# The second attention's query projection as two half-length products on the two column halves of TensorE

## The diff under test

The projection writes its 64 values for the second half of the sequence on partitions 64 to 127 and for the first half on 0 to 63, as two products of 256 columns each. ScalarE and VectorE make the high and low parts from these halves (three copies of 256 columns and one of 512 in place of three of 512; two subtractions of 256 in place of one of 512), and the score products for the maxima are paired as blocks 0 with 2 and 1 with 3, as q3 and q4 now hold different halves.

```diff
+HS = S // 2
...
# ScalarE, keys(n)
-                    until(act, q_r, n + 1)
-                    act.activation(q4[R:2 * R, :], ap[R:2 * R, 1, :], ACT.Copy).then_inc(q4_r, 1)
-                    act.activation(q3[0:R, :], ap[0:R, 1, :], ACT.Copy).then_inc(q3_r, 1)
-                    act.activation(q2[0:R, :], ap[0:R, 1, :], ACT.Copy).then_inc(q2_r, 1)
+                    until(act, q_r, 2 * n + 2)
+                    act.activation(q4[R:2 * R, HS:], ap[R:2 * R, 1, HS:], ACT.Copy).then_inc(q4_r, 1)
+                    act.activation(q3[0:R, HS:], ap[R:2 * R, 1, HS:], ACT.Copy).then_inc(q3_r, 1)
+                    act.activation(q3[0:R, 0:HS], ap[0:R, 1, 0:HS], ACT.Copy).then_inc(q3_r, 1)
+                    until(act, q3_r, 2 * n + 2)
+                    act.activation(q2[0:R, :], q3[0:R, :].bitcast(F32), ACT.Copy).then_inc(q2_r, 1)
...
# VectorE, rotate(n)
-                    until(dve, q_r, n)
+                    until(dve, q_r, 2 * n)
...
# VectorE, keys(n)
-                    dve.tensor_tensor(q2[R:2 * R, :], ap[R:2 * R, 1, :], q4[R:2 * R, :].bitcast(F32),
+                    until(dve, q3_r, 2 * n + 1)
+                    dve.tensor_tensor(q2[R:2 * R, HS:], ap[R:2 * R, 1, HS:], q4[R:2 * R, HS:].bitcast(F32),
                                       ALU.subtract).then_inc(qlo_r, 1)
+                    until(dve, q3_r, 2 * n + 2)
+                    dve.tensor_tensor(q2[R:2 * R, 0:HS], ap[0:R, 1, 0:HS], q3[0:R, 0:HS].bitcast(F32),
+                                      ALU.subtract).then_inc(qlo_r, 1)
...
# VectorE, step
-                    for j in range(SJ):
-                        until(dve, smax_r, SJ * n + j + 1)
+                    for i, j in enumerate((0, 2, 1, 3)):
+                        until(dve, smax_r, SJ * n + i + 1)
...
# TensorE, keys(n, b, parity)
-                        mm = pe.matmul(ap[:, 1, :], wqr[parity][:, c, :], q[:, c, :], start=(c == 0),
-                                       stop=(c == QC - 1))
-                    mm.then_inc(q_r, 1)
+                        made = [pe.matmul(ap[half * R:(half + 1) * R, 1, half * HS:(half + 1) * HS],
+                                          wqr[parity][:, c, half * R:(half + 1) * R],
+                                          q[:, c, half * HS:(half + 1) * HS], start=(c == 0), stop=(c == QC - 1))
+                                for half in (0, 1)]
+                    for mm in made:
+                        mm.then_inc(q_r, 1)
...
# TensorE, step: qlo_r and q3_r are waited for at 2 * n + 2
-                    for j in range(0, SJ, 2):
+                    for j in (0, 1):
                         pe.matmul(ap[:, j, :], q3[0:R, j * P:(j + 1) * P], k2[0:R, :], start=True,
                                   stop=True).then_inc(smax_r, 1)
-                        pe.matmul(ap[:, j + 1, :], q4[R:2 * R, (j + 1) * P:(j + 2) * P], k2[R:2 * R, :], start=True,
+                        pe.matmul(ap[:, j + 2, :], q4[R:2 * R, (j + 2) * P:(j + 3) * P], k2[R:2 * R, :], start=True,
                                   stop=True).then_inc(smax_r, 1)
```

More of the change, by code:

```diff
@@ L1684, in step @@
                     until(pe, klo_r, n + 1)
-                    until(pe, qlo_r, n + 1)
+                    until(pe, qlo_r, 2 * n + 2)
                     if b == 0:
                         until(pe, vlo_r, h + 1)
-                    until(pe, q3_r, n + 1)
+                    until(pe, q3_r, 2 * n + 2)
                     until(pe, q2_r, n + 1)
-                    for j in range(0, SJ, 2):
+                    for j in (0, 1):
                         pe.matmul(ap[:, j, :], q3[0:R, j * P:(j + 1) * P], k2[0:R, :], start=True,
                                   stop=True).then_inc(smax_r, 1)
-                        pe.matmul(ap[:, j + 1, :], q4[R:2 * R, (j + 1) * P:(j + 2) * P], k2[R:2 * R, :], start=True,
+                        pe.matmul(ap[:, j + 2, :], q4[R:2 * R, (j + 2) * P:(j + 3) * P], k2[R:2 * R, :], start=True,
                                   stop=True).then_inc(smax_r, 1)
```

## The computation

```python
q_hk = (hidden_q @ Wq.T).reshape(Bv, Sv, H, K)
q_big = jnp.einsum('bshk,hkq->bshq', q_hk, w_kc_q)        # 384 per head
q_big = _apply_rope(q_big, sin_q[None, :, None, :], cos_q[None, :, None, :])
kv_r = _apply_rope(kv_c, sin_k[None], cos_k[None])
q_r = jnp.einsum('bshq,hqr->bhsr', q_big, W_qr)           # 384 -> 64: the query projection
k_r = jnp.einsum('bld,hdr->bhlr', kv_r, W_kr)
scores = jnp.einsum('bhsr,bhlr->bhsl', q_r, k_r)
attn = jax.nn.softmax(scores, axis=-1)
ctx_c = jnp.einsum('bhsl,bld->bhsd', attn, kv_r)
ctx_lat = jnp.einsum('bhsd,hkd->bhsk', ctx_c, w_kc_kv)
return ctx_lat.transpose(0, 2, 1, 3).reshape(Bv, Sv, H * K) @ Wo.T
```

## Where the time went without the edit

| What | Before |
|---|---|
| time, median of 3 runs | 2718.76 us (2714.97 to 2720.74) |
| the profiled execution: time, span | 2718.9 us, 2716.8 us |
| mean granted TensorE clock | 0.926 |
| PE busy over the span | 2322.8 us (85%) |
| VectorE, ScalarE, GpSimd busy | 1516.2, 1180.1, 1224.5 us |
| query projection (L1674), 384 matmul records | 175.5 us, mean 593 ns |

### One profiled run, no edit

The page is one execution under the profiler, slowest core; times in us unless marked ns, Lnnn a source line. Parts: engine busy times, 40 slices in busy tenths (PEclk is TensorE's granted clock), DMA queues, the critical chain, the costliest instruction groups (busy, mean ns, idle before and its releaser), DMA issues. The chain is left out here.

```text
span 2716.8 us, 47249 instructions
## 1 busy us (share of the span) xinstructions
PE 2322.8 (85%) x11148; PEld 1756.5 (65%) x11149; DVE 1516.2 (56%) x2981; ACT 1180.1 (43%) x2092; POOL 1224.5 (45%) x1158
## 2 busy tenths in 40 slices
PE   5530999999999549999999999999999995499997
PEld 3330888888888436666666666666666664498997
DVE  5642544544545355656666666666666663534774
ACT  4320555555555334444444444444444443223553
POOL 1775344434444334444444444444445442075665
PEclk8655999999999769999999999999999996599998
DMA  3578788888888630000000000000000003236875
GB/s 135 226 285 301 183 189 186 190 185 186 188 184 184 145 124 1 16 17 16 16 16 16 0 16 16 16 16 16 16 16 0 16 1 132 90 70 175 241 240 138
DMA packets 132222, 285.38 MB, mean 105 GB/s; under 512 B 35216, under 2 KB 39696, under 8 KB 129936
## 3 DMA queue, kind: packets, MB, share of 16 engines
q0 software_dynamic: 43360, 101.25, 18.3%
q1 hardware_dynamic: 80112, 143.75, 16.3%
q10 hardware_dynamic: 8640, 39.33, 4.4%
HBM read 168.82 MB, written 115.43 MB: 105 GB/s over the span
## 5 line engine op out<-in xcount | busy, mean ns | idle before, releaser
L1513 POOL TENSOR_TENSOR X<-X,s_pT 128x512 f32<-128x512 f32 x256 | 323.0, 1297 | 520.0 <-ACT s_pT L1556 520.0
L779 POOL DMA_INDIRECT sum_a<-e_y,e_sidx x146 | 229.3, 1570 | 368.4 <-ACT e_y L824 352.1
L1717 PE MATMUL s_b<-s_pT,kv 128*128 128x512 f32 x512 | 231.4, 595 | 0.0
L1618 DVE TENSOR_REDUCE s_top<-s_a 128x1 f32<-128x512 f32 x256 | 159.0, 683 | 102.4 <-PE s_a L1691 72.6
L936 PE MATMUL e_gu<-e_gw,e_x_hi 128*128 (+1 forms) x584 | 211.3, 362 | 0.0
L888 DVE TENSOR_TENSOR e_hT_lo<-e_ht,e_hT_hi 128x256 fp32r<-128x256 f32 x146 | 62.0, 425 | 255.2 <-ACT e_hT_hi L819 255.2
L937 PE MATMUL e_gu<-e_gw,e_x_hi 128*128 (+1 forms) x584 | 198.0, 339 | 0.0
L938 PE MATMUL e_gu<-e_gw,e_x_lo 128*128 (+1 forms) x584 | 197.8, 339 | 0.0
L1674 PE MATMUL s_a<-s_q,s_wqr 128*128 128x512 f32 x384 | 175.5, 593 | 3.2 <-DVE s_q L1595 1.8
L824 ACT ACTIVATE e_y<-e_dn,e_meta 128x512 f32 (+1 forms) x146 | 100.5, 688 | 172.6 <-PE e_dn L948 157.6
L1509 POOL TENSOR_TENSOR s_s<-s_s,s_pT 128x512 f32<-128x512 f32 x128 | 163.2, 1275 | 22.3 <-POOL s_s L1505 10.0
(11 more groups left out here) (367 smaller groups left out, 6469.0 us busy)
## 6 DMA issues: line engine op xcount, KB each, us to landing
e_x<-slots SPq DMA_DIRECT2D x147, 256.0 KB
f_raw_gu<-in_gu_b SPq DMA_DIRECT2D x17, 1408.0 KB, 6.3
e_raw_gu<-in_gu_a ACTq DMA_DIRECT2D x30, 768.0 KB, 5.2
e_raw_dn<-in_dn_a ACTq DMA_DIRECT2D x30, 512.0 KB, 4.8
f_raw_dn<-in_dn_b SPq DMA_DIRECT2D x17, 768.0 KB, 9.4
slots<-a_pad SPq DMA_DIRECT2D x33, 280.0 KB, 4.8
t_acc<-sum_a SPq DMA_DIRECT2D x8, 1024.0 KB
s_raw<-in_heads SPq DMA_DIRECT2D x16, 512.0 KB
```

Of the source, the lines that this page charges most:

```text
L779: pool.indirect_dma_start(out=accs[s], out_offset=bass.IndirectOffsetOnAxis(ap=sidx[:, s:s + 1], axis=0), in_=y[:, s, :], in_offset=None, ...
L1513: pool.tensor_tensor(rows, rows, y[:, j, :], ALU.add).then_inc(x_r, 1)
L1618: dve.tensor_reduce(top[:, j:j + 1], ap[:, j, :], AX_X, ALU.max).then_inc(top_r, 1)
L1717: mm = pe.matmul(bp[:, 0, :], kv[:, SJ * b + j, :], pT[:, j, :], start=(j == 0), stop=(j == SJ - 1))
```

## Timing with the edit

Faster: a run takes 1.2% less time than it did.

The changed kernel takes 2687.57 us (median of 4 runs, 2686.79 to 2688.19) against 2719.02 us for the kernel before, 31.45 us less. The ratio is 0.9882, with a 95% interval of 0.987 to 0.9894.

The account below looks back on a forecast made before the run. It took TensorE to bound nearly everything in the second attention. Gains of 48 x 0.3 and 15 x 0.9 us summed to 28 us, giving 2691 us, between 2670 and 2714.

Parts of the forecast that it names:

- The projection's own time: Query projection in the second attention: two 256-column halves run beside each other, staggered, so 2.74 us becomes some 1.5 us.
- The cap by VectorE: In three steps of four, VectorE's third chunk and c_lo come late, so only 0.3 us comes through, 48 times.
- The step that ends a head: Every fourth step: TensorE reaches the projection late and c_lo is ready, so about 0.9 us comes through, 15 times.
- ScalarE's copies: Copies of the projection's halves: about as long as before, three short ones for two of 0.59, with 0.9 us slack.
- The switches of array shape: Around the projection on TensorE: two more switches, about 0.2 us together, sized from the row-split pairs.
- The rival: Projection halves do not overlap: 2.74 us stays, 0.3 us is added to each of 64 steps, about 2738 us; slower 0.09.

## Review

### Why the prediction was right in its mechanism and sum, and wrong in some of its terms

**The main cause.** The kernel gains 31.45 us, 1.2%, because the two 64-column halves of the projection run beside each other on TensorE. With both halves put on the same columns, all else nearly equal, twelve passes took 2.80 us instead of 1.51, and the kernel 2746.85 us instead of 2687.57. With the full-width projection put back and the rest of the change kept it took 2727.90 us, slower than the kernel before (2720.82 beside it). Between the first and the last of the 64 steps the trace with the full-width projection put back has 1233.40 us, so the projection alone is worth 35.6 us (1197.79 with it) and the rest of the change, the new copies, subtractions and score pairs, costs 4.6 us (1228.80 before). The Trainium skill's page "TensorEngine Tiling (Array Packing)", in its section on key properties under "Tiling Modes", says that different tiles can load weights and multiply in parallel; these runs agree, with 2.80 against 1.51 us.

**The projection's own time: right.** The forecast was some 1.5 us in place of 2.74, from the reasoning that the two fp32 passes of one half stay in sequence and the halves overlap staggered. Measured: 1.51 us where nothing is waited for. The trace bears out the order too: a pass of one half starts 0.006 us after that of the other, so nearly together, and after the first pair one pair follows the other every 0.22 us. On the same columns the single passes follow each other every 0.22 us.

**The cap by VectorE: right in kind, somewhat too strong.** The forecast let only 0.3 us of each of 48 common steps through, because VectorE gives the third rotated chunk and the low part of the context (c_lo), which the output product needs, late. Inside the loop over two heads 35 of these steps gained 0.38 us each. The cap is shown by leaving work out: with the third chunk's rotation left out of both kernels the common step fell from 19.25 to 18.32 us, 0.93 us, and the distance of the whole grew from 31.45 to 53.7 us. Of the two it is the third chunk that caps: the first weight load of the output product follows the start of the last projection pass by 0.31 us both in the changed kernel, where c_lo ended 0.12 us before that load, and with the rotation left out, where it ended 1.42 us before.

The 48 steps are not alike, as the forecast took them. Seven, ahead of a pass's end, gained only 0.11 us each: with the full-width projection put back they are 0.28 us longer than before, so the rest of the change takes most of the gain there. Six stand behind the loop, where VectorE starts the third chunk's last operation about 0.3 us earlier after ScalarE's copy c_hi. Five of them went from about 19.0 to about 18.2 us. The sixth, the last step of all, became 1.40 us shorter, but it is as short with the full-width projection put back, so that is not the projection's doing. Over the 48 common steps the gain was about 20 us against 14.4 forecast, and 3.7 of the 5.2 us beyond it come from the six behind the loop.

**The step that ends a head: right for nine of fifteen.** The forecast was 0.9 us in each of 15 such steps. Nine gained 0.92 to 0.97 us (20.11 to 19.17 us inside a pass), since TensorE comes late to the projection there and VectorE has the third chunk ready. The other six, which end a pass of the loop over two heads and go back to its start, gained only about 0.5 us (0.32 to 0.78), from 20.69 to 20.99 us down to 20.19 to 20.43. The mean of the 15 was 0.76 us, 11.4 us in all against 13.5 forecast. This was the failed step: it took all steps that end a head as alike, and put the rest of the change at nothing, as ScalarE's copies would take about as long as before. With the full-width projection put back and the rest kept, the six are 0.58 us longer than before on the mean, so the rest takes back about half of the 1.08 us that the projection brings there. The timeline at such a pass end, VectorE and TensorE's transposes of the maxima before, and then the same with the first approximate score product after:

```profile
1486.99 0.69 DVE L1612 TENSOR_TENSOR s_q<-s_a,s_q 64x512 fp32r<-64x512 f32 x1 [0.82 <-ACT s_q L1534]
...
1490.19 2.48 DVE L1618 TENSOR_REDUCE s_top<-s_a 128x1 f32<-128x512 f32 x4 [2.50 <-PE s_a L1693]
...
1492.82 0.60 PE L1705 MATMUL s_b<-ident,s_top 128*1 128x128 f32 x4 [0.94 <-DVE s_top L1618]
```

```profile
1479.03 0.42 DVE L1619 TENSOR_TENSOR s_q<-s_a,s_q 64x256 fp32r<-64x256 f32 x1
...
1480.29 0.50 PE L1701 MATMUL s_a<-s_k,s_q 64*128 64x512 f32 x1
...
1482.00 2.48 DVE L1625 TENSOR_REDUCE s_top<-s_a 128x1 f32<-128x512 f32 x4 [2.55 <-PE s_a L1703]
...
1484.63 0.60 PE L1715 MATMUL s_b<-ident,s_top 128*1 128x128 f32 x4 [1.32 <-DVE s_top L1625]
```

Between the last operation of a pass and the first of the next VectorE has 2.50 and 2.55 us without work, in both kernels. After the change the approximate scores, from which it takes the maxima, start at 1480.29 (L1701); elsewhere in the loop the first maximum follows that start by about 0.65 us, here by 1.71. TensorE then stands idle for the maxima, 0.94 us before and 1.32 us after; at the other steps of the loop this is 0.3 us at most. So VectorE and not TensorE sets the time there. The rest of the change also makes VectorE's last work longer, as two subtractions of 0.43 and 0.42 us stand for one of 0.69.

**The switches of array shape: mis-sized.** Two were forecast at about 0.2 us together, from the row-split products. With both halves on the same columns, where switches and shapes are paid and nothing overlaps, the stretch from the last key matmul to the end of the first output matmul is 3.56 us against 3.21 before, so switches, narrower loads and shorter passes cost 0.35 us together. The passes themselves are 0.06 us of it (2.80 against 2.74), which leaves 0.29 us for the two switches and the loads beside them. With the third rotation left out the passes are 1.23 us shorter than before and the stretch 0.94, which leaves 0.29 us again. For the step that ends a head the forecast's own terms, 2.74 less 1.5 less 0.2, would give 1.04 us; it named 0.9 without a working, and that is what came in nine of the fifteen. The Trainium skill's page "TensorEngine Tiling (Array Packing)", in the same section, says that a change of tiling mode drains the engine. The trace agrees in kind: the projection starts 0.33 us after the start of the last key matmul, 0.23 us before the change.

**The rival did not occur.** The forecast's other side was that the halves do not overlap, at about 2738 us. With both halves put on the same columns, which is that case, the kernel took 2746.85 us, 26 us more than the kernel before in place of the 19 forecast.

Two errors offset each other in the forecast of 2691 us. The projection was worth more than the 28 us forecast (35.6 us between the first and the last step), and the rest of the change, put at nothing, cost 4.6 us. That the sum came within 4 us of the measured time is in part luck.

### What to carry to other kernels

Where a product has 64 output columns and the array has 128, splitting the moving side into two halves on the two column halves nearly halves its time (2.74 to 1.51 us here), but ask first which engine delivers the last operand: 0.93 us was on offer in a common step and 0.38 came through, as VectorE's chunk arrived too late. To see whether the parts truly run beside each other, put them on the same columns and compare; and undo the main edit alone, since its helpers can cost something (4.6 us in the steps and 7.1 us of the whole time here) that the gain hides. Read steps at the ends of loop passes by themselves: another engine may set the time there.

### What the runs showed that was not expected

- At the end of a loop pass VectorE stands without work for about 2.5 us, in both kernels. The six steps there were slower than the others of their kind by 0.6 to 0.9 us before, and by 1.0 to 1.3 us after. The Trainium skill's page "Runtime: NRT & Kernel Launch", in "Instruction fetch mechanics", says that a taken branch whose target is not at hand waits for a DMA fetch of it. The trace of the changed kernel has four transfers on the instruction queue between 1479 and 1484 us, around this wait, and two in the 19 us before; it does not say for which engine they are, and no run here shows whether that is what VectorE waits for.
- In the step ahead of each pass end ScalarE starts its copy of the negative maxima 1.00 us after the start of the transposes and not 0.72, seven times, which makes 19.14 to 19.15 us of 18.9. The longer step shows in every run with the new copies (19.52 to 19.54 us with the full-width projection) and in none without. In the changed kernel a transfer on the instruction queue starts 0.65 to 0.92 us after each of the seven copies, but no run here says why the copy is late.
- Behind the loop, with the same work, common steps are faster by 0.27 us before and by 0.7 us after.
